# A graph network on one core: one sign product per sort turn, projection chunks one turn later, and the skip branch two blocks per pass

## Chip, cores and metric

The kernel runs on one core of one Trainium2 chip. The metric is the device time of one execution in microseconds. Three executions of the kernel before took 2580.02 us in the median (2578.28 to 2581.21).

## What is computed

There are 6250 nodes with 96 features and 106250 edges (`src`, `dst`; `dst` comes sorted, self loops included). Two layers follow each other, each behind a layer norm and a ReLU.

```python
def layer0(h, qW, kW, vW, src, dst):           # attention over the edges, 4 heads
    q, k, v = h[src] @ qW, h[dst] @ kW, h[dst] @ vW
    e = exp(clip(sum(q * k, per head), -10, 10))
    w = e / (segment_sum(e, src)[src] + 1e-8)
    return h + segment_sum(w * v, src)
def layer1(h, src, dst, W_gcn, b_gcn, W_lin, b_lin):   # graph convolution and a skip branch
    deg = segment_sum(1, dst with loops)
    agg = segment_sum((h @ W_gcn)[src] / sqrt(deg[src] * deg[dst]), dst)
    return mish(agg + b_gcn + h @ W_lin + b_lin)
h = relu(layernorm(x)); x = x + layer0(h, ...)
h = relu(layernorm(x)); x = x + layer1(h, ...)
```

## The kernel before

The kernel is written with explicit semaphores; each engine runs its own program in order. Nodes lie in NS = 50 blocks of 128. The execution has four stages.

**Sort (start to about 273 us).** The edges are sorted by `src`. Each of the 128 partitions ("lanes") holds 1024 keys. DVE first sorts inside the lanes, as a bitonic network of min and max pairs (`order`, L1132; a pair is the two instructions of L1153 and L1154). Then come seven turns, s = 0 to 6 on ACT and PE. In a turn, for each half h of the lane: ACT copies the keys to `plain` times a sign of +1 or -1 for each lane (L524, `signs[:, s]`); PE transposes them to `psA[h]` (L813); DVE copies part (L1185) and merges across lanes in s + 1 steps. In all turns but the last of them each step handles the descending and the ascending parts apart, with four instructions (L1192, L1193); PE transposes back to `psB[h]` (L818); ACT copies both halves to `keys[0]`, times the next sign (L529, `signs[:, s + 1]`, semaphore `s_signed`). Then DVE merges inside the lanes: one pair over the whole lane (step HALF, L1202), then nine steps for each half, and `s_lane[1][h]` frees the next turn's L524.

Between the turns, in `between(s)`, other work is placed on each engine. ACT and PE work out q, k and v in five chunks of ten blocks (`project_chunk`, L831, L843, L540 to L549), chunk s in turn s; ACT makes the activations of chunk s + 1 before it (`activate`, L584). The table `kv_table` is written from SP (`store_table`). Ahead of the turns ACT counts the keys above 49 bounds (`count_above`, L515), takes the layer norm's sums (L571, L575) and runs `activate(0)`. After turn 5 ACT copies `pair1`. DVE checks in `between(0)` whether `dst` is sorted (`disorder`, L1287 to L1295), then derives counts and tile data in turns 5 and 6. With these inputs the second sort (`sort(0)`) is not taken.

**Attention (about 285 to 1426 us).** 55 passes of 16 tiles of 128 edges; POOL gathers a row set of `kv_table` for each tile.

**Between the layers (to about 1482 us).** Layer norm, projection with `W_gcn` and the store of `g_table`.

**Convolution (about 1482 to 2544 us), then the end on DVE and ACT.** POOL gathers 832 rows of 128 edges (`gathers_by_row`, L478), four to a group, into a ring of 64. The edges are in `dst` order, and a tile is the part of one row that falls into one block of nodes, so a row that straddles two blocks is used by two tiles: 832 rows make 880 tiles, and the tile at a given row is the further ahead of it in number the more blocks are past. PE and DVE go over the tiles in 55 passes of four groups of four (`convolve`, L1052 and L1573): DVE makes one-hot matrices (L1369), PE multiplies (L1065) once `s_arrived` says that the rows a group needs are there, DVE adds to `sums` (L1385). ACT goes over the rows, not the tiles (`feeds`, L748): at each landing of four rows it copies the next indices (L563).

The skip branch lies inside these loops, one block of nodes to each of the first 50 passes. It passes through ACT, which does its parts only after its own wait for the rows of the same number:

```python
act.wait_ge(s_got[1][g], i * 64 + 64)
feed(1, i + 1, g)
if skip and g == 0: ... nc.scalar.copy(stage[...], H[... i ...]).then_inc(s_sstage, 1)   # L756
if skip and g == 2: ... nc.scalar.copy(hT[...], psA[0][...]).then_inc(s_shT, 1)          # L762
```

PE waits in pass i of the tiles for the first of these before its transpose (L1072, behind group 1) and for the second before its product (L1077, behind group 3). DVE takes the product up in the next pass (`skip_branch`, L1564, L1569).

## Time and profile before

| | |
|---|---|
| median of three executions | 2580.02 us |
| profiled execution, its time | 2580.77 us |
| profiled execution, its span | 2578.7 us |
| first turn of the sort to its end | 96 to 273 us |
| first to last gather of the convolution | 1482.5 to 2524.9 us |
| busy share of the span: PE, DVE, ACT, POOL | 57%, 62%, 25%, 65% |

The span is the time from the first to the last instruction on the core; 2.07 us of the execution's own time lie outside it. A busy share is a mean over stages with different limits, so the stages are read one by one.

### The profile page before, as it was taken

How to read it: one execution, taken by the hardware profiler on the slowest of the kernel's cores; microseconds unless marked ns; L12 is line 12 of the kernel's file. 1: busy time of each engine (PE TensorE's matmuls, PEld its weight loads, DVE VectorE, ACT ScalarE, POOL GpSimd, SP SyncE). 2: the span in 40 equal slices, each digit the busy share in tenths (PEclk: the TensorE clock that was granted, in tenths of full speed). 3: DMA queues.
4: the chain of work that ended last, by engine and by line, in shares of the span. 5: the costliest groups of instructions: out<-in, count | busy, mean ns of one | idle time of the engine just before them, and what ended most of it. 6: DMA issues, size and time to landing. Idle time of an engine off the chain costs nothing.

```text
span 2578.7 us, 42030 instructions
## 1 busy us (share of the span) xinstructions
PE 1479.4 (57%) x7690; PEld 1330.2 (52%) x7691; DVE 1606.0 (62%) x6612; ACT 644.1 (25%) x1926; POOL 1673.6 (65%) x1743
## 2 busy tenths in 40 slices
PE   0353588787778877877767544444444444444453
PEld 0232477787678867866766534433343343433342
DVE  9788677777777777777778644434433344334446
ACT  8742233333333333333322500000000000000003
POOL 0000577777777777777777177777777777777771
PEclk9965555656665566566677655555555555555555
DMA  1010222222222222222222111111111111111111
GB/s 55 16 46 16 85 76 76 76 76 76 76 76 76 76 76 76 76 77 76 78 79 78 53 39 39 40 39 39 39 40 39 40 39 39 40 39 40 39 39 45
DMA packets 93132, 144.79 MB, mean 56 GB/s; under 512 B 41920, under 2 KB 64768, under 8 KB 93088
## 3 DMA queue, kind: packets, MB, share of 16 engines
q0 software_dynamic: 69424, 128.86, 18.6%
q1 hardware_dynamic: 22672, 14.30, 1.8%
q10 hardware_dynamic: 992, 1.14, 0.1%
q8 instruction: 15, 0.25, 0.0%
q14 instruction: 29, 0.24, 0.0%
HBM read 133.14 MB, written 11.05 MB: 56 GB/s over the span
## 4 chain that ended last, share of the span: by engine, by line
POOL 37%; issue 26%; DVE 13%; DMA 8%; PE 7%; ACT 5%; DVEq 2%; POOLq 1%; SPq 0%; ACTq 0%
POOL arena L478 22%; POOL arena L460 15%; DMA arena<-kv_table,idx_ring 7%; DVE sums L1385 3%; PE psC L1065 2%; DVE arena L1153 2%; ACT G L515 2%; DVE arena L1154 2%; DVE hot_b L1403 1%; DMA arena<-g_table,idx_ring 1%; PE psB L843 1%; DVE low_hot L1408 1%; PE psC L952 1%; ACT H L584 1%; ACT H L575 1%
## 5 line engine op out<-in xcount | busy, mean ns | idle before, releaser
L460 POOL DMA_INDIRECT arena<-kv_table,idx_ring x880 | 863.4, 981 | 268.1 <-issue 258.3
L478 POOL DMA_INDIRECT arena<-g_table,idx_ring x832 | 789.1, 948 | 307.2 <-issue 251.1
L1385 DVE TENSOR_TENSOR sums<-sums,psC 128x100 f32 (+1 forms) x1760 | 440.9, 250 | 376.5 <-PE psC L1065 280.7
L1065 PE MATMUL psC<-arena,hot 128*128 x1760 | 419.0, 429 | 259.7 <-DVE sums L1385 126.2
L1065 PEld LDWEIGHTS psC<-arena,hot 128*128 128x128 f32 x1760 | 385.9, 330 | 296.0 <-issue 296.0
L952 PE MATMUL psC<-dst_i,hot 128*128 128x100 f32 x1760 | 391.4, 393 | 147.2 <-DVE dst_i L1456 147.1
L952 PEld LDWEIGHTS psC<-dst_i,hot 128*128 128x128 f32 x1760 | 342.0, 289 | 173.4 <-issue 150.2
L923 PE MATMUL psB<-Q,hotT 128*128 x1768 | 394.3, 398 | 26.6 <-DVE src_i L1420 24.4
L923 PEld LDWEIGHTS psB<-Q,hotT 128*128 128x128 f32 x1768 | 368.0, 307 | 40.8 <-issue 40.7
L1420 DVE TENSOR_TENSOR src_i<-psB,arena 128x384 f32<-128x384 f32 x220 | 122.5, 557 | 261.2 <-DMA arena<-kv_table,idx_ring 252.0
L563 ACT COPY idx_ring<-pair 128x4 int32 (+1 forms) x208 | 39.9, 193 | 971.5 <-DMA arena<-g_table,idx_ring 971.5
L1369 DVE TENSOR_SCALAR hot<-iota_n,key_l 128x128 f32<-128x128 f32 x880 | 201.4, 301 | 111.4 <-issue 103.2
L1408 DVE TENSOR_SCALAR low_hot<-iota_b,low_b 128x128 bf16<-128x128 bf16 x880 | 202.1, 269 | 0.0
L432 POOL DMA_INDIRECT rows<-list,tile_row_i x14 | 13.5, 966 | 273.6 <-DMA list<-arena 269.7
L1403 DVE TENSOR_SCALAR hot_b<-iota_b,key_l 128x128 bf16<-128x128 bf16 x880 | 174.9, 304 | 0.0
L642 ACT CAST hotT<-psA 128x512 f32<-128x512 bf16 x220 | 128.6, 585 | 144.5 <-PE psA L908 142.1
L635 ACT ACTIVATE dst_i<-src_i 128x16 f32<-128x16 f32 x220 | 47.4, 216 | 444.9 <-DVE src_i L1442 444.9
L1077 PE MATMUL psB<-gl_w,hT 96*128 96x96 f32 x100 | 36.3, 466 | 204.6 <-ACT hT L762 204.6
L651 ACT CAST hot<-hot_b 128x512 f32<-128x512 bf16 x222 | 137.9, 621 | 0.0
L1077 PEld LDWEIGHTS psB<-gl_w,hT 96*128 96x128 f32 x100 | 25.4, 315 | 214.7 <-ACT hT L762 214.7
L1153 DVE TENSOR_TENSOR arena<-arena 128x256 f32<-128x256 f32 (+4 forms) x314 | 124.4, 396 | 18.2 <-ACT arena L529 14.0
L908 PE MATMUL psA<-ident_b,hot_b 128*128 128x128 bf16 x888 | 129.0, 294 | 2.5 <-DVE hot_b L1369 2.5
(207 smaller groups left out, 1565.2 us busy)
## 6 DMA issues: line engine op xcount, KB each, us to landing
arena<-kv_table,idx_ring POOLq DMA_INDIRECT x880
arena<-g_table,idx_ring POOLq DMA_INDIRECT x832, 2.4
kv_table<-hot SPq DMA_DIRECT2D x10, 480.0 KB, 2.9
g_table<-G SPq DMA_DIRECT2D x10, 240.0 KB, 2.3
out_x<-arena SPq DMA_DIRECT2D x4, 480.0 KB
list<-pair ACTq DMA_DIRECT2D x1, 832.0 KB, 5.4
arena<-list SPq DMA_DIRECT2D x1, 768.0 KB, 4.5
list<-arena SPq DMA_DIRECT2D x2, 208.0 KB
```

The costliest lines, as they stand in the source:

```text
L460: nc.gpsimd.indirect_dma_start(out=got[:, n, :], out_offset=None, in_=table, in_offset=bass.IndirectOffsetOnAxis(ap=idx_ring[:, n:n + 1], ...
L478: nc.gpsimd.indirect_dma_start(out=ring[:, n, :], out_offset=None, in_=table, in_offset=bass.IndirectOffsetOnAxis(ap=idx_ring[:, n % TPI:n ...
L651: nc.scalar.copy(hot[:, place, :, :], hot_b[:, place, :, :]).then_inc(s_wide, 1)
L908: mm = nc.tensor.transpose(turned_hot[g % 2][:, j * P:(j + 1) * P], hot_b[:, g, j, :], ident_b[:])
L923: mm = nc.tensor.matmul(psB[p][:, j * D:(j + 1) * D], hotT[:, p, j * P:(j + 1) * P], Q[:, bass.ds(b, 1), :].rearrange("p a d -> p (a d)"), ...
L952: mm = nc.tensor.matmul(psC[p][:, j * MSG:(j + 1) * MSG], hot[:, g, j, :], msg[:, p, j, :], start=True, stop=True)
L1065: mm = nc.tensor.matmul(psC[p][:, j * D:(j + 1) * D], hot[:, g, j, :], row, start=True, stop=True)
L1153: c(nc.vector.tensor_tensor(least[1], lo[0], hi[0], ALU.min))
L1369: ins = nc.vector.tensor_scalar((hot if k else hot_b)[:, g, j, :], (iota_n if k else iota_b)[:], key_l[:, bass.ds(i * TPI + (off * GRP + j ...
L1385: nc.vector.tensor_tensor(at, at, psC[p][:, j * width:(j + 1) * width], ALU.add).then_inc(s_add[k], 1)
L1403: return nc.vector.tensor_scalar(hot_b[:, ahead, j, :], iota_b[:], key_l[:, bass.ds(i * TPI + ((g + 3) * GRP + j), 1)], None, ALU.is_equal)
L1408: return nc.vector.tensor_scalar(low_hot[:, j, :], iota_b[:], low_b[:, bass.ds(i * TPI + (g * GRP + j), 1)], None, ALU.is_equal)
```

## The change

- A product of neighbouring signs, `flips[:, s] = signs[:, s] * signs[:, s + 1]`, is made once. ACT multiplies `plain` with it, so the keys are in the sign of the next stage when they are merged across lanes. All merges are upward, with two instructions a step, and no sign is put on afterwards.
- ACT copies only the lower half back to `keys[0]` (`s_home`). DVE makes the step HALF from `keys[0]` and `psB[1]`, and PE waits for it (`s_halves`) before its `between(s)`.
- 11 of the 49 counts (HELD) and `activate(0)` move from ahead of turn 0 into `between(0)` on ACT. `project_chunk(n)` moves from turn n to turn n + 1 on ACT and PE, and the copies of `pair1` from turn 5 to turn 6.
- The skip branch does two blocks in each of the first 25 passes instead of one in each of 50; stage and turned copy follow each other at successive groups, on ACT, PE and DVE.

```diff
+    HELD = 11
+        flips = sb("flips", [P, ACROSS])
+        s_halves = [sem(f"halves_ordered{k}") for k in range(2)]
-        s_signed = [[sem(f"signs_on{k}{h}") for h in range(2)] for k in range(2)]
+        s_home = [sem(f"lower_half_home{k}") for k in range(2)]
@@ ACT sort_turns
-                                             scale=signs[:, s:s + 1]).then_inc(s_plain[k][h], 1)
-                    for h in range(2):
-                        cut = slice(h * HALF, (h + 1) * HALF)
-                        act.wait_ge(s_back[k][h], s + 1)
-                        nc.scalar.activation(keys[0][:, cut], psB[h][:, :], ACT.Copy,
-                                             scale=signs[:, s + 1:s + 2]).then_inc(s_signed[k][h], 1)
+                                             scale=flips[:, s:s + 1]).then_inc(s_plain[k][h], 1)
+                    act.wait_ge(s_back[k][0], s + 1)
+                    nc.scalar.copy(keys[0][:, 0:HALF], psB[0][:, :]).then_inc(s_home[k], 1)
                     between(s)
@@ ACT
-            count_above(0, src_i, range(NB // 4, NB))
+            count_above(0, src_i, range(NB // 4, NB - HELD))
             project_chunk = projection(0)
-            activate(0)
             def between(s):
+                if s == 0:
+                    count_above(0, src_i, range(NB - HELD, NB))
                 if s < len(CHUNKS):
-                    if s + 1 < len(CHUNKS):
-                        activate(s + 1)
-                    project_chunk(s, s == 0)
-                if s == len(CHUNKS):
+                    activate(s)
+                if 1 <= s <= len(CHUNKS):
+                    project_chunk(s - 1, s == 1)
+                if s == len(CHUNKS) + 1:
                     nc.scalar.copy(pair1[:, :, 0], dst_i[:])
@@ ACT feeds
-                    if skip and g == 0:
-                        if not first:
-                            act.wait_ge(s_sT, i)
+                    b = i * 2 + g // 2
+                    if skip and g % 2 == 0:
+                        if not (first and g == 0):
+                            act.wait_ge(s_sT, b)
-                    if skip and g == 2:
+                    if skip and g % 2 == 1:
-            with act.Fori(1, NS) as i:
+            with act.Fori(1, NS // 2) as i:
                 feeds(i, True)
-            with act.Fori(NS, ROWS // TPI - 1) as i:
+            with act.Fori(NS // 2, ROWS // TPI - 1) as i:
                 feeds(i, False)
@@ PE
                         mm.then_inc(s_back[k][h], 1)
+                    pe.wait_ge(s_halves[k], s + 1)
                     between(s)
             def between(s):
-                if s < len(CHUNKS):
-                    project_chunk(s, s == 0)
+                if 1 <= s <= len(CHUNKS):
+                    project_chunk(s - 1, s == 1)
@@ PE convolve: transpose behind groups 0 and 2 (was 1), product behind groups 1 and 3 (was 3)
-            with pe.Fori(1, NS) as i:
+            with pe.Fori(1, NS // 2) as i:
                 convolve(i, False, True)
@@ DVE sort
-                                if s < ACROSS:
-                                    order(source, to, TURNS << e, TURNS << s, True, after, upper)
-                                    after = order(source, to, TURNS << e, TURNS << s, False, 0, upper, done)
-                                else:
-                                    after = order(source, to, TURNS << e, 0, None, after, upper, done)
+                                after = order(source, to, TURNS << e, 0, None, after, upper, done)
-                        for h in range(2):
-                            dve.wait_ge(s_signed[k][h], s)
+                        dve.wait_ge(s_home[k], s)
+                        dve.wait_ge(s_back[k][1], s)
+                        c(nc.vector.tensor_tensor(keys[1][:, 0:HALF], keys[0][:, 0:HALF], psB[1][:, :], ALU.min))
+                        nc.vector.tensor_tensor(keys[1][:, HALF:LANE], keys[0][:, 0:HALF], psB[1][:, :], ALU.max
+                                                ).then_inc(s_halves[k], 1)
@@ DVE convolve
-                    if addend and g < 2 and not (first and g < 2):
-                        skip_branch(i - 1, g)
+                    if addend and not (first and g < 2):
+                        skip_branch(i * 2 + (g // 2 - 1), g % 2)
-            with dve.Fori(1, NS) as i:
+            with dve.Fori(1, NS // 2) as i:
```

## Rows read from the trace of the kernel before

**Rows 1.** The page's groups: operation, count, busy us, mean ns, idle before it.
```profile
L478 POOL DMA_INDIRECT arena<-g_table,idx_ring x832 | 789.1, 948 | 307.2 <-issue 251.1
```

**Rows 2.** Timeline of ACT around turns 0 and 1: start us, duration us.
```profile
89.52 0.97 ACT L515 ACTIVATE G<-src_i,bounds 128x832 bf16<-128x832 int32 x1
...
90.50 3.67 ACT L584 ACTIVATE H<-X,centre,rstd 128x96 f32<-128x96 f32 x10
94.07 1.32 ACT L524 ACTIVATE arena<-arena,signs 128x512 f32<-128x512 f32 x2
...
100.50 3.68 ACT L584 ACTIVATE H<-X,centre,rstd 128x96 f32<-128x96 f32 x10
104.08 0.41 ACT L540 COPY hT<-psA 96x128 f32<-96x128 f32 x2
...
114.67 1.34 ACT L524 ACTIVATE arena<-arena,signs 128x512 f32<-128x512 f32 x2
...
121.83 0.69 ACT L529 ACTIVATE arena<-psB,signs 128x512 f32<-128x512 f32 x1 [1.50 <-PE psB L818]
```

**Rows 3.** Timeline of DVE, turns 0 and 1; in brackets the idle time before.
```profile
80.50 0.42 DVE L1154 TENSOR_TENSOR arena<-arena 128x256 f32<-128x256 f32 x1
...
88.15 0.59 DVE L1295 CAST low_b<-arena 128x832 bf16<-128x832 int32 x1
96.11 0.42 DVE L1185 COPY arena<-psA 128x256 f32<-128x256 f32 x1 [7.37 <-PE psA L813]
...
100.69 0.69 DVE L1153 TENSOR_TENSOR arena<-arena 128x512 f32<-128x512 f32 x1 [2.00 <-ACT arena L529]
...
116.16 0.42 DVE L1185 COPY arena<-psA 128x256 f32<-128x256 f32 x1 [0.98 <-PE psA L813]
...
122.61 0.69 DVE L1153 TENSOR_TENSOR arena<-arena 128x512 f32<-128x512 f32 x1 [2.00 <-ACT arena L529]
```

**Rows 4.** Timeline of DVE, the start of turns 2, 3 and 4.
```profile
137.39 0.42 DVE L1185 COPY arena<-psA 128x256 f32<-128x256 f32 x1 [0.24 <-PE psA L813]
...
160.85 0.42 DVE L1185 COPY arena<-psA 128x256 f32<-128x256 f32 x1 [0.67 <-PE psA L813]
...
185.74 0.42 DVE L1185 COPY arena<-psA 128x256 f32<-128x256 f32 x1 [0.24 <-PE psA L813]
```

**Rows 5.** Timeline of DVE, one merge step of four instructions, one of two.
```profile
187.11 0.29 DVE L1153 TENSOR_TENSOR arena<-arena 128x128 f32<-128x128 f32 x1
...
188.04 0.29 DVE L1153 TENSOR_TENSOR arena<-arena 128x128 f32<-128x128 f32 x1
...
245.66 0.42 DVE L1153 TENSOR_TENSOR arena<-psA,arena 128x256 f32<-128x256 f32 x1
...
246.44 0.43 DVE L1153 TENSOR_TENSOR arena<-arena 128x256 f32<-128x256 f32 x1
```

**Rows 6.** Groups of DVE by shape, 0 to 480 us: count, busy us, mean ns.
```profile
L1153 DVE TENSOR_TENSOR arena<-arena 128x256 f32<-128x256 f32 x204 | 85.6, 419 | 3.0
...
L1153 DVE TENSOR_TENSOR arena<-psA,arena 128x256 f32<-128x256 f32 x2 | 0.8, 424 | 0.1
```

**Rows 7.** Waits from 1500 to 2480 us: in total, times, longest us.
```profile
ACT idx_ring L563 <- DMA arena<-g_table,idx_ring: 922.4, 195, 5.0
...
PEld psB L1077 <- ACT hT L762: 209.3, 41, 5.5
```

**Rows 8.** Timeline, PE at the last skip product, then the last gather.
```profile
2481.68 0.74 PE L1077 MATMUL psB<-gl_w,hT 96*128 96x96 f32 x2 [5.14 <-ACT hT L762]
...
2523.97 0.94 POOL L478 DMA_INDIRECT arena<-g_table,idx_ring  x1 [0.30 <-issue]
```

**Rows 9.** Stages: PE, PEld, DVE, ACT, POOL busy (count), clock, DMA share, GB/s.
```profile
2462.00:2482.00 20.00, 8.60 (x37) 7.59 (x36) 7.05 (x30) 1.13 (x6) 15.13 (x17) 0.59 0.16 39
...
2508.20:2519.90 11.70, 8.08 (x32) 7.13 (x32) 7.20 (x32) 0.00 (x0) 8.89 (x10) 0.50 0.16 38
```

**Rows 10.** Timeline, the first group of the convolution, then the stage after it.
```profile
1486.29 0.94 POOL L478 DMA_INDIRECT arena<-g_table,idx_ring  x1 [0.30 <-issue]
...
1488.86 2.02 PE L1065 MATMUL psC<-arena,hot 128*128 x8 [9.32 <-SPq L404]
...
1491.03 1.44 DVE L1385 TENSOR_TENSOR sums<-sums,psC 128x96 f32 x4 [1.79 <-PE psC L1065]
...
2543.77 1.16 DVE L1604 TENSOR_TENSOR arena<-sums,dinv 128x960 f32<-128x960 f32 x1 [0.23 <-DVE sums L1385]
```

More of the change, by code:

```diff
@@ L1066, in convolve @@
                     mm.then_inc(s_part[1], 1)
-                    if skip and g == 1:
-                        pe.wait_ge(s_sstage, i + 1)
-                        if not first:
-                            pe.wait_ge(s_shT, i)
+                    b = i * 2 + g // 2
+                    if skip and g % 2 == 0:
+                        pe.wait_ge(s_sstage, b + 1)
+                        if not (first and g == 0):
+                            pe.wait_ge(s_shT, b)
                         nc.tensor.transpose(psA[0][0:D, 0:P], stage[:, 0, 0, :], ident[:]).then_inc(s_sT, 1)
-                    if skip and g == 3:
-                        pe.wait_ge(s_shT, i + 1)
-                        if not first:
-                            pe.wait_ge(s_skip, i)
+                    if skip and g % 2 == 1:
+                        pe.wait_ge(s_shT, b + 1)
+                        if not (first and g == 1):
+                            pe.wait_ge(s_skip, b)
                         nc.tensor.matmul(psB[0][:, 0:D], hT[:, 0, :], gl_w[:, D:2 * D], start=True, stop=True
@@ L1080, in _ @@
             convolve(0, True, True)
-            with pe.Fori(1, NS) as i:
+            with pe.Fori(1, NS // 2) as i:
                 convolve(i, False, True)
-            with pe.Fori(NS, ITERS) as i:
+            with pe.Fori(NS // 2, ITERS) as i:
                 convolve(i, False, False)
@@ L1592, in _ @@
             skip_branch(NS - 1, 1)
-            with dve.Fori(NS, ITERS) as i:
+            with dve.Fori(NS // 2, ITERS) as i:
                 convolve(i, False, False)
```

13 lines of the change are left out of this document (8 added, 5 removed).

## The prediction

> **What bounds the kernel now.** I read the page first, then the chain that ended last, then a timeline of each engine at the two places that the change touches, and last the waits of the convolution. The page gives the kernel away as POOL's over most of its length: 832 gathers of 948 ns with 251.1 us of issue between them in the convolution, 1.25 us apart [rows 1], and a like stage in the attention. Neither number of gathers changes. What can change is what lies ahead of the first gather (the sort) and what lies behind the last one.
>
> In the sort the chain runs over ACT until the first turn: counts, `activate(0)` without a gap, then L524 at 94.07 [rows 2]. DVE had the first half ready at 80.50 + 0.42 = 80.9, was through with `disorder` at 88.15 + 0.59 = 88.74, and idled 7.37 us until 96.11 [rows 3]. From then on DVE is the engine of the sort, but it stands still twice a turn: 2.00 us while `psB` goes through PE and ACT [rows 3], and 0.98, 0.24, 0.67 and 0.24 us at the start of turns 1 to 4, where ACT was still in a projection chunk when the half was ready [rows 3, 4].
>
> In the convolution the reader is to see that PE is not held by the rows. ACT does its skip copies after its wait for the rows of the same number, 922.4 us of waits on the gathers, and PE waits for ACT's turned copy at L1077, 41 times and 209.3 us [rows 7]. So the skip branch ties pass i of the tiles to pass i of the rows, though the tiles could run ahead of the rows (880 against 832 at the end). The tie ends with block 49, whose product starts at 2481.68 [rows 8]. Five passes of tiles are left, and now PE and DVE run at their own pace, 11.7 us a pass against 20 us before [rows 9]. They end at 2543.77 - 0.23 = 2543.54 [rows 10], although the last gather was issued at 2523.97 [rows 8].
>
> **The change, part by part, the sort.**
>
> (a) The start of turn 0. Eleven counts at 90.50 - 89.52 = 0.98 us and `activate(0)` at 94.07 - 90.50 = 3.57 us leave the way to L524 [rows 2]: 10.8 + 3.6 = 14.4 us, so ACT would be free at 79.7 and now waits for DVE's half at 80.9. From L524 to DVE's copy it takes 96.11 - 94.07 = 2.04 us, so the turned half is there at 83.0, before DVE is through with `disorder` at 88.74. DVE's idle 7.37 us go whole [rows 3]. Gain 7.4 us. What is late next is DVE itself.
>
> (b) Upward merges. The six turns that had four instructions a step have 1 to 6 steps for each half, so 2 x 21 = 42 steps. A step of four took 188.04 - 187.11 = 0.93 us, one of two, with the same 512 elements a lane, takes 246.44 - 245.66 = 0.78 us [rows 5]. The last step of a row, whose successor waits for nothing, saves slightly less, so I take 0.14 us: 42 x 0.14 = 5.9 us. All lies on DVE, which is the path here. Bounds: 0.12 and 0.15 us a step, 5.0 to 6.3 us.
>
> (c) The way back. After DVE's last merge at 122.61 - 2.00 = 120.61 PE's transpose takes until ACT's copy at 121.83, 1.22 us, and that copy until DVE's 122.61, 0.78 us [rows 2, 3]. The second part is gone where DVE reads `psB[1]` itself. ACT's copy of the lower half remains, but it starts when the first half is turned back and lies beside the merges of the second half; in turn 0, where these are shortest (about 1.15 us), it ends about 0.4 us ahead of PE's second transpose. If that cover were gone it would cost 0.78 us once. Seven turns by 0.78 = 5.5 us. Two instructions a turn now read PSUM. The rows show no price for this: 424 ns against 419 for the same shape [rows 6]. I take zero; by those rows it is at most 14 x 0.01 = 0.1 us.
>
> Here the Trainium skill gives another number. Its page "VectorE: DVE Perf Modes", section on the TRN2 errata, gives VectorE a fixed 120 cycles for a PSUM source against 58 for an SBUF source at 0.96 GHz. By it the 14 reads would cost 0.065 us more each, 0.9 us in all, and the sort would gain 0.9 us less. The trace disagrees in its one like pair (424 against 419 ns).
>
> (d) The chunks one turn later. In turn 0 ACT now has counts and `activate(0)`. With (b) and (c), DVE starts its lane merges at 88.8 + 4.58 - 0.28 - 0.78 = 92.3 (4.58 is 100.69 - 96.11) and ends them 14.5 us later (100.69 to 116.16 - 0.98) at 106.8. ACT comes home from its copy at about 91.75, does 10.8 + 3.6 us of held work and reaches L524 at 106.1; 2.04 us later, at 108.2, DVE has its half: a new gap of 1.4 us where there was one of 0.98 [rows 2, 3]. In turns 1 to 4 ACT does `activate` and a chunk as before, 14.2 us from 100.50 to 114.67 [rows 2], but starts sooner against DVE, as only the lower half is copied home: 1.5 us ahead of DVE's lane merges in turn 1 and more in each later turn, against 0.2 us behind 100.69 before. PE's new wait `s_halves` ends 1.3 us after DVE starts (two instructions of L1153's 128x512 form, issued 0.6 us apart); behind it on PE stands the chunk's first transpose, and behind that ACT's copy L540, which ACT reaches only 3.6 us after its own start. So the chunk ends at most 12.7 us after DVE's start, 1.5 to 2 us more for L524 and PE make 14.5, about DVE's 14.5: the gaps of 0.24, 0.67 and 0.24 close. Net 1.15 - 0.4 = 0.75 us. Bounds: minus 1.5 us (each chunk late by half a microsecond) to 2.1 us (no gap at all).
>
> Moved at no cost: chunk 4, ten blocks without an `activate`, fits beside DVE's 14.5 us in turn 5 ahead of `columns_of`, which DVE wants after that turn's merges. The `pair1` copies, each about as long as a count, lie beside the last lane merges; the store of list1 that ACT issues after them is wanted only with list0, which waits for those merges. The ten stores of `kv_table` on SP come one turn later; the last is issued in turn 5, and the list0 stores queued behind it wait for the end of turn 6. POOL needs `kv_table` only after list0. If one of these covers failed it would cost at most a chunk's remainder, about 1 us. The product of the signs, one instruction on DVE, lies ahead of the loads of the edges.
>
> Sum of the sort: 7.4 + 5.9 + 5.5 + 0.75 = 19.5 us. Everything up to the convolution moves forward by it; the gathers of the attention follow on list0 as before.
>
> **The convolution.** (e) With two blocks a pass the tie ends after row pass 25 of 52. At that point 400 rows are in; a block of nodes takes 832 / 49 = 17 rows, so the tiles are 23 behind what they could be. At 11.7 us a pass against 20 they catch up within two to three passes, and then each group waits for its rows alone. The last group of tiles needs the last four rows, and the one before it the four before. So the end is: last gather at 2523.97, group's product 1488.86 - 1486.29 = 2.57 us later, the adds 1491.03 - 1488.86 = 2.17 us after that, 1.44 us long: 2530.15, against 2543.54 [rows 8, 10]. Gain 13.4 us. Bounds: 0 if the lag of the tiles stays, 13.4 if it is gone. In between, each group still owed when the last row lands costs 11.7 / 4 = 2.9 us. I take the upper end, as 5.0 us pass between landings and a group takes 2.9.
>
> In the first 25 passes there are more skip operations, but a pass has 20 us and busy times of 8.6 on PE, 7.1 on DVE and 1.1 on ACT [rows 9]; another block adds under 1.3 us to any of them. ACT's feeds stand behind the new waits (`s_sT` at group 1 and 3), which PE meets within one group's time of the landing before; the index they bring is wanted three landings later. I cost this at zero; its cover is those 15 us.
>
> **Sum.** 19.5 + 13.4 = 32.9 us. Against the profiled execution's own time: 2580.77 - 32.9 = 2547.9. That execution was 0.75 us over the median, so the forecast for the median is 2547.1; I say 2547.5.
>
> **The rivals.**
> 1. *The tail stays.* Something else than the skip branch (the adds on DVE, or a slot wait) keeps the tiles behind the rows until the end. For it: PE also waited for DVE's adds in those passes. Against: the pass takes 11.7 us where no skip block is in it, rows still coming [rows 9]. Then only the sort's 19.5 us count: 2561. Chance 7%.
> 2. *The sort gives a half.* ACT, with counts and chunks, stays the limit in each of turns 0 to 4: another 1.5 us lost a turn, 7 us in all. For it: ACT's and DVE's ends in turns 1 to 4 lie within a microsecond of each other. Against: ACT's earlier start. 2554.5. Chance 12%.
> 3. *The other side: gathers starve in the first half of the convolution.* ACT feeds the indices and has two more waits on PE in a pass. Were a feed late by more than its three landings, POOL would stop. It decides only from 33 / 25 = 1.3 us a pass, a pass of 21.3 us instead of 20; twice that gives 2613. Against it stand the busy times above. Chance 3%.
>
> **How the numbers follow.** The forecast's case has 78%, with its own range of 2543 to 2552 from the bounds of (b) to (e). The range 2542 to 2558 takes in rival 2 and leaves out rivals 1 and 3 and some of the first case. A measurement of this kernel tells about 0.2%, 5.2 us, from no change. Faster by over 0.2%: 0.95. Within it: 0.02. Slower: 0.03.
>
> **What would show each step.** (a) DVE's first copy from `psA` near 88.8 us. (b) Two instructions a step, 0.78 us apart. (c) DVE's idle before its HALF step 1.2 us instead of 2.00, with PE as its releaser. (d) Idle before L1185 near 1.4 us in turn 1 and none later. The first gather of the attention 19.5 us earlier. (e) From 500 us into the convolution PE waits for SP at L1065, no longer for ACT; DVE's last adds end 6.2 us after the start of the last gather. The prediction is wrong if POOL's gathers in the first 25 passes are more than 1.25 us apart, or if the tiles do not reach the rows.

## The result, and the profile after

The changed kernel took 2550.34 us, median of 4 executions (2546.33 to 2552.92), against 2580.05 us of the kernel before on the same chip. The ratio is 0.9884 (95% interval 0.9867 to 0.9901): 29.7 us less. The forecast was 2547.5 us, 32.6 us less. The profiled execution took 2552.92 us with a span of 2551.1 us, 27.6 us below the span of before.

To see where the gain arises I read the same nine moments out of every trace: the eight of this table, in us, and the end, ahead of which nothing changed (-0.03). The stage between two neighbours ran faster or slower by:

| stage, until | before | after | gain in it | forecast |
|---|---|---|---|---|
| DVE's first copy from `psA` in turn 0 | 96.11 | 88.81 | 7.30 | 7.4 |
| the tile table, behind the sort | 273.45 | 254.36 | 11.79 | 12.1 |
| first gather of the attention | 285.07 | 268.29 | -2.31 | 0 |
| last gather of the attention | 1415.27 | 1397.52 | 0.97 | 0 |
| `deg`, behind the attention | 1426.02 | 1410.41 | -2.14 | 0 |
| first gather of the convolution | 1482.52 | 1468.68 | -1.77 | 0 |
| last gather of the convolution | 2523.97 | 2508.52 | 1.61 | 0 |
| the scaling behind the last adds | 2543.77 | 2516.11 | 12.21 | 13.4 |

Both parts of the change did nearly what the sum said: 19.1 and 12.2 us, 1.6 us less than the forecast's 32.9. Another 3.6 us net went in stages for which the sum has no term: -2.3, +1.0, -2.1, -1.8 and +1.6.

The timeline of DVE in the sort: start us, duration us, in brackets the idle time before.
```profile
88.18 0.59 DVE L1300 CAST low_b<-arena 128x832 bf16<-128x832 int32 x1
88.81 0.42 DVE L1190 COPY arena<-psA 128x256 f32<-128x256 f32 x1
...
92.44 0.69 DVE L1201 TENSOR_TENSOR arena<-arena,psB 128x512 f32<-128x512 f32 x1 [1.29 <-PE psB L820]
93.04 0.68 DVE L1202 TENSOR_TENSOR arena<-arena,psB 128x512 f32<-128x512 f32 x1
...
107.99 0.42 DVE L1190 COPY arena<-psA 128x256 f32<-128x256 f32 x1 [1.07 <-PE psA L815]
```
The 7.37 us of idle time in [rows 3] are gone. The HALF step (L1201 and L1202) waits 1.29 us, for PE, where it waited 2.00 us for ACT. Turn 1 begins behind a gap of 1.07 us.

The groups of DVE by shape from 60 to 270 us say that this holds in all turns: count, busy us, mean ns, idle before.
```profile
L1158 DVE TENSOR_TENSOR arena<-arena 128x256 f32<-128x256 f32 x198 | 83.8, 423 | 3.9
L1159 DVE TENSOR_TENSOR arena<-arena 128x256 f32<-128x256 f32 x199 | 83.6, 420 | 0.0
...
L1190 DVE COPY arena<-psA 128x256 f32<-128x256 f32 x14 | 5.8, 416 | 1.1 <-PE psA L815 1.1
...
L1201 DVE TENSOR_TENSOR arena<-arena,psB 128x512 f32<-128x512 f32 x7 | 4.8, 688 | 9.0 <-PE psB L820 9.0
L1202 DVE TENSOR_TENSOR arena<-arena,psB 128x512 f32<-128x512 f32 x7 | 4.8, 680 | 0.0
...
L1158 DVE TENSOR_TENSOR arena<-arena 128x512 f32<-128x512 f32 x1 | 0.7, 693 | 0.0
```
L1190's idle time over all turns is 1.1 us, so the gaps of [rows 4] have closed. L1201 takes one operand from PSUM and lasts 688 ns; the same operation with both in SBUF lasts 693.

The waits of PE from 1960 to 2510 us: in total, times, longest.
```profile
PE psC L1068 <- SPq L407: 273.1, 95, 3.1
PE psC L1068 <- DVE sums L1390: 24.2, 12, 3.6
```
PE waits for the rows, which SP hands on, and no longer for ACT's turned copy as in [rows 7]. The end, on PE, POOL and DVE:
```profile
2506.18 2.02 PE L1068 MATMUL psC<-arena,hot 128*128 x8 [2.93 <-SPq L407]
2512.47 2.02 PE L1068 MATMUL psC<-arena,hot 128*128 x8 [4.27 <-SPq L407]
...
2507.27 0.94 POOL L481 DMA_INDIRECT arena<-g_table,idx_ring  x1 [0.31 <-issue]
2508.52 0.95 POOL L481 DMA_INDIRECT arena<-g_table,idx_ring  x1 [0.30 <-issue]
...
2514.63 1.44 DVE L1390 TENSOR_TENSOR sums<-sums,psC 128x96 f32 x4 [4.74 <-PE psC L1068]
2516.11 1.16 DVE L1609 TENSOR_TENSOR arena<-sums,dinv 128x960 f32<-128x960 f32 x1
```
The tiles have caught up with the rows: the scaling (L1604 in [rows 10]) starts 7.59 us behind the last gather's start, where it was 19.80. The product starts 12.47 - 8.52 = 3.95 us behind that gather, not 2.57 us as in [rows 8, 10].

### The profile page after: what moved, and what is told of

Same layout as the page of the kernel before. It is cut to its first block, busy times and chain, and to the rows that moved or that the text cites. A ratio compares the mean times of both kernels' runs of the same rounds, so it can differ in the third digit from the quotient of the medians.

```text
span 2551.1 us, 42071 instructions
## 1 busy us (share of the span) xinstructions
PE 1500.5 (59%) x7690; PEld 1333.1 (52%) x7691; DVE 1602.9 (63%) x6529; ACT 643.6 (25%) x1919; POOL 1670.9 (65%) x1743
## 4 chain that ended last, share of the span: by engine, by line
POOL 38%; issue 25%; DVE 18%; DMA 9%; PE 4%; ACT 2%; DVEq 1%; POOLq 1%; SPq 0%; ACTq 0%
POOL arena L481 24%; POOL arena L463 15%; DMA arena<-kv_table,idx_ring 8%; DVE arena L1158 4%; DVE arena L1159 4%; DVE sums L1390 3%; DVE hot_b L1408 1%; DMA arena<-g_table,idx_ring 1%; PE psC L1068 1%; DVE low_hot L1413 1%; PE psC L955 1%; DVE dst_i L1461 1%; PE psB L926 1%; DVE src_i L1442 1%; PE psB L1027 0%
## 5 line engine op out<-in xcount | busy, mean ns | idle before, releaser
L1068 PE MATMUL psC<-arena,hot 128*128 x1760 | 441.2, 433 | 440.6 <-SPq L407 327.0
L435 POOL DMA_INDIRECT rows<-list,tile_row_i x14 | 13.4, 955 | 254.5 <-DMA list<-arena 250.6
L1461 DVE TENSOR_TENSOR dst_i<-arena,dst_i 128x384 f32<-128x384 f32 x220 | 121.1, 551 | 0.0
L1442 DVE TENSOR_REDUCE src_i<-src_i 128x16 f32<-128x384 f32 x220 | 120.2, 546 | 0.0
L946 PE MATMUL psD<-bkt_hot,low_hot 128*128 128x50 bf16 x880 | 75.1, 214 | 74.7 <-DVE low_hot L1413 74.1
```

What stands on the lines that cost most here:

```text
L1068: mm = nc.tensor.matmul(psC[p][:, j * D:(j + 1) * D], hot[:, g, j, :], row, start=True, stop=True)
L1442: nc.vector.tensor_reduce(score[:, p, :], prod.rearrange("p t (h d) -> p (t h) d", d=DH), AX.X, ALU.add).then_inc(s_red, 1)
L1461: nc.vector.tensor_tensor(msg[:, p, :, 0:D].rearrange("p t (h d) -> p t h d", h=HEADS), rows4[:, :, D:2 * D].rearrange("p t (h d) -> p t h ...
```

## Experiments

Times are medians; each ratio is to the kernel before on the same chip. "Stage" is always the stage of the table above.

**1 to 3. One part alone.** e1 has the old sort and the new skip branch; e2 the new sort and the old skip branch; e3 only moves 11 counts, `activate(0)`, the chunks and the copies of `pair1`. Each is built from the hunks of the diff ahead of the prediction, the others left as before.

> Only the skip branch is changed (two blocks in each of the first 25 passes), on the kernel before. My theory (the tie to the rows ends early, the tiles reach the rows, the last group is late by one landing only): 12 to 13.4 us faster than before, with DVE's last adds 6 to 7.6 us behind the start of the last gather. Rival (the tail is a limit of DVE and PE and stays): no change, the last adds 19.6 us behind the last gather.

> All of the sort's changes, the skip branch as before. My theory: the sort ends 19 us sooner and nothing behind it gives it back, 19 us faster. Rival (what lies between the sort and the first gather, and between the layers, gives some back each time): 14 to 16 us faster, with the sort itself still ending 19 us sooner. The tail of the convolution stays 19.6 us behind the last gather.

> On the kernel before, only the work placed between the turns is moved: 11 counts and the first activations into turn 0, each projection chunk one turn later, the pair copies into turn 6. Signs, four-instruction steps and both copies home stay. Theory: the first turn starts at 88.8 instead of 96.1 us (7.4 us), and since ACT here comes home no sooner, the idle before the next turn is 1 to 2 us in turn 1 and stays near 0.5 us in turns 2 to 5: 6 to 7 us faster in all. Rival (the moves themselves cost, the gain came from the other edits): under 3 us.

e1: 2565.0 us, ratio 0.9945 (0.9932 to 0.9959); the tail gained 11.84 us, and the whole 15.5 where 12 to 13.4 were expected. e2: 2560.27 us, 0.9928 (0.9914 to 0.9941); the sort ended 254.04, 19.4 us sooner, and the tail gained nothing (-0.18). e3: 2574.93 us, 0.9977 (0.9968 to 0.9986); turn 0 began at 88.29, 7.8 us sooner, and 0.6 us of it were given back until the sort's end. The whole gained 5.6 us where 6 to 7 were expected, as the attention stage, whose code is that of before, was 1.7 us longer. On DVE's timeline of e3 one reads why the sort gave some back: the way back is still 2.00 us, and the gap ahead of turn 1 is 1.51 us.
```profile
92.88 0.69 DVE L1155 TENSOR_TENSOR arena<-arena 128x512 f32<-128x512 f32 x1 [2.00 <-ACT arena L530]
...
108.87 0.42 DVE L1187 COPY arena<-psA 128x256 f32<-128x256 f32 x1 [1.51 <-PE psA L815]
```
The parts live in different stages and each gives there nearly what it gives in the whole. As whole times they give 15.5 and 20.3 us, in sum 35.8 and more than the 29.7 of the change. Most of the difference is one stage: between the layers e1 gained 1.9 us and e2 3.7, and the change lost 1.8 (the account of the prediction says why). So e2's 20.3 us do not show that nothing gives the sort's gain back, as its theory had it: the handover to the attention lost 2.4 us there, as in the change, and the stage between the layers made up for it.

**4. Upward merges alone.** The flips and the two-instruction steps, with both halves copied home by ACT and nothing moved. Of the edit only the merge steps are shown.

```diff
-                                if s < ACROSS:
-                                    order(source, to, TURNS << e, TURNS << s, True, after, upper)
-                                    after = order(source, to, TURNS << e, TURNS << s, False, 0, upper, done)
-                                else:
-                                    after = order(source, to, TURNS << e, 0, None, after, upper, done)
+                                after = order(source, to, TURNS << e, 0, None, after, upper, done)
```

> On the kernel before, only the sign product and the upward merges: two instructions a step instead of four, both halves still copied home by ACT, nothing moved. Theory: 42 steps by 0.14 us, the sort ends 5.9 us sooner, less what waits for ACT's chunks, which do not get shorter but start with the way home: 5 to 6 us faster. Rival (the step is limited by the elements, not the instructions): under 2 us.

2568.87 us, ratio 0.995 (0.9936 to 0.9963). The sort ended at 267.27, 6.2 us sooner, for 5.9 forecast; 0.25 us of it lie ahead of turn 0. But the whole was 11.7 us faster, outside the theory's 5 to 6: the attention stage, whose code was that of before, took 1124.0 us and not 1130.2. That made experiment 9 necessary.

**5. The ties moved to the other end.** Two skip blocks a pass as in the change, but in passes 25 to 49, so that their number and work are the change's and only the end of the tie is that of before. The loops of PE are shown; those of ACT and DVE are changed alike.

```diff
-                    b = i * 2 + g // 2
+                    b = i * 2 - NS + g // 2
...
-            convolve(0, True, True)
+            convolve(0, True, False)
             with pe.Fori(1, NS // 2) as i:
+                convolve(i, False, False)
+            convolve(NS // 2, False, True, True)
+            with pe.Fori(NS // 2 + 1, NS) as i:
                 convolve(i, False, True)
-            with pe.Fori(NS // 2, ITERS) as i:
+            with pe.Fori(NS, ITERS) as i:
```

> The changed kernel, but its two skip blocks a pass lie in passes 25 to 49 instead of 0 to 24; same instructions, same amount a pass. My theory (what matters is when the last tie to the rows ends): the tiles are again behind at the end and the tail comes back, DVE's last adds 18 to 20 us behind the last gather's start, 12 us slower than the changed kernel, so about 17 us faster than before. Rival (the doubled or halved number of passes with skip work matters): as the changed kernel, 29 us faster than before.

2569.38 us, ratio 0.9955 (0.9939 to 0.9972). The tail was 25.16 us where 18 to 20 were expected, and PE's waits from 1960 to 2510 us are for ACT again:
```profile
PE psB L1083 <- ACT hT L764: 88.0, 50, 2.1
PE psA L1078 <- ACT stage L758: 70.0, 26, 23.1
```
So two blocks a pass do not remove the tail; an early end of the tie does. That the tail is 5.4 us longer than before's 19.80 fits where the last tie hangs: here the turned copy comes at the landing of group 3, before at that of group 2, and landings are 5.0 us apart. No run here isolates this.

**6. Eight counts held instead of eleven** (`HELD = 8`), for the gap of turn 1.

> The changed kernel with 8 counts held for turn 0 instead of 11. ACT reaches the first sign product 2.9 us later, at 82.8 us, which DVE's own work until 88.7 covers, and is through with turn 0's work 2.9 us sooner: DVE's idle of 1.07 us ahead of turn 1 goes. Theory: the sort ends 1.0 to 1.1 us sooner, about 1 us faster than the changed kernel, within the spread of its executions. Rival (ACT is late for turn 0 already): turn 0 starts later than 88.8.

2546.5 us, ratio 0.9871 (0.9855 to 0.9888). The gap is gone, DVE copies from `psA` at 106.96 and not at 107.99, turn 0 still begins at 88.93, and the sort ends 0.9 us sooner. The medians' 3.8 us are not clear of noise, as the intervals of the two ratios overlap, and in the profiled executions they hold more than the gap: this time `deg` did not lose its 2.1 us, and the stage between the layers was 2.3 us shorter.

**7. One more gather behind the last.** A row into an unused tile, so the last row that counts is not the last transfer.

```diff
+                nc.gpsimd.indirect_dma_start(
+                    out=stage[:, 1, 0, :], out_offset=None, in_=table,
+                    in_offset=bass.IndirectOffsetOnAxis(ap=idx_ring[:, TPI - 1:TPI], axis=0)).then_inc(s_more, 16)
+                pool.wait_ge(s_more, 16)
```

> The changed kernel with one more gather at the end of the convolution, into a tile that nobody reads, to see the last needed gather's landing when it is not the last. In the changed kernel the last group's product starts 3.95 us behind the last gather's start, others 2.57 to 2.66. Theory A (a gather's landing is late when none follows it): the product starts 2.6 us behind the needed one, 1.3 us sooner. Theory B (the landing is late by the wait on code loading or by chance): it stays at 3.9 us.

2547.46 us, ratio 0.9874 (0.9857 to 0.989). The timelines of POOL and PE:
```profile
2504.69 0.94 POOL L482 DMA_INDIRECT arena<-g_table,idx_ring  x1 [0.30 <-issue]
2505.94 0.94 POOL L489 DMA_INDIRECT stage<-g_table,idx_ring  x1 [0.30 <-issue]
...
2508.62 2.02 PE L1073 MATMUL psC<-arena,hot 128*128 x8 [4.20 <-SPq L408]
```
Still 3.93 us with another gather behind it. So it does not matter that nothing follows. The landings say more. For the last gather but one and for the last of the changed kernel, and then for the added gather here, the view of their line has:
```profile
L481 POOL DMA_INDIRECT arena<-g_table,idx_ring x1: 945/945/945, 2507.3 to 2507.3; - x1
DMA to landing us min/median/max: 3.4/3.4/3.4
...
L481 POOL DMA_INDIRECT arena<-g_table,idx_ring x1: 946/946/946, 2508.5 to 2508.5; - x1
DMA to landing us min/median/max: 3.7/3.7/3.7
...
L489 POOL DMA_INDIRECT stage<-g_table,idx_ring x1: 944/944/944, 2505.9 to 2505.9; - x1
DMA to landing us min/median/max: 3.9/3.9/3.9
```
The median of all 832 is 2.4 us. In every one of the 14 traces, that of the kernel before too, it is the same two gathers that land late, after 3.4 to 3.6 and 3.7 to 3.9 us. They are the ones that fetch padding: 106250 edges fill 830 rows of 128 and 10 places more, so the last row but one has 118 padding indices and the last row nothing else, all pointing at one row of `g_table`. The added gather takes its indices from the column that the last row used. That many fetches of one row are what is slow is thus likely, but no run here changes the padding; and the last group's release waits for it.

**8. A longer jump.** DVE jumps over the second sort's code to get from the sort to the attention. 83 one-column memsets in the jumped-over branch, not executed, change only how far.

```diff
             with dve.If(unsorted > 0):
                 v = Chain(dve, s_vf)
                 dve.wait_ge(s_list0, 32)
+                for _ in range(83):
+                    nc.vector.memset(spread[:, 0:1], 0.0)
```

> The changed kernel with 83 more DVE instructions inside the second sort, which is jumped over and never runs, so the jump is about as much longer as the change made it shorter. Theory (the 2.3 us lost between the sort and the first gather of the attention is DVE's wait for its own code after the jump, and depends on where the code lies): the idle of 7.86 and 1.5 us around the jump changes, towards 6.5 and 0 if the code lies well. Rival (it is contention of the loads and gathers there): the idle stays at 7.86 and 1.5 us.

2541.4 us, ratio 0.9853 (0.9836 to 0.9869). DVE at the jump, first of the changed kernel, then of this one:
```profile
264.73 0.07 DVE L1357 MEMSET partner<- 128x16 int32 x1 [7.86 <-issue]
...
266.82 0.29 DVE L1368 TENSOR_TENSOR key_l<-key_l,node_i 128x128 f32<-128x128 f32 x1 [1.50 <-issue]
```
```profile
264.68 0.07 DVE L1359 MEMSET partner<- 128x16 int32 x1 [7.67 <-issue]
266.06 0.69 DVE L1367 TENSOR_SCALAR partner<-psA 128x512 int32<-128x512 int32 x1 [0.44 <-PE psA L903]
```
DVE stands for 7.9 us with nothing that the profile names (6.56 us in the kernel before), and in the changed kernel for 1.50 us a second time. Instructions that never ran took the second one away, and 1.66 of the 2.31 us with it. All ten kernels with the whole new sort stand 7.2 to 7.9 us; the eight of them without the memsets have the second stall, of 1.47 to 1.64 us, and the two with them do not. It is not the length of the jump as such: experiment 4's kernel lacks the same 84 instructions of the branch and stands 6.32 us, once. What decides seems to be where the code comes to lie, which fits that DVE fetches code there; that it is contention falls for the second stall. The Trainium skill, "Runtime: NRT & Kernel Launch", section on instruction fetch mechanics, says that a taken branch to a target outside the fetched window waits for a DMA fetch; the trace agrees in kind. Its packets of kind "instruction" on queue q14 fit both stalls, though the trace does not say for which engine they are: from the sort's end to DVE's next instruction there is 1 before and in experiment 4, and there are 2 in the changed kernel and here; in the 16 us from the sort's end there are 4 in the changed kernel and 3 here. And the attention stage was again 6.0 us shorter, with its code unchanged.

**9. What the attention's 6 us are.** Between 300 and 1270 us the group of gathers has, in the changed kernel, in experiment 4 and in experiment 8:
```profile
L463 POOL DMA_INDIRECT arena<-kv_table,idx_ring x753 | 740.7, 984 | 229.4 <-issue 220.9 <-DVE dst_i L1461 7.9 <-ACT idx_ring L563 0.6
```
```profile
L461 POOL DMA_INDIRECT arena<-kv_table,idx_ring x758 | 739.9, 976 | 230.9 <-issue 227.6 <-ACT idx_ring L563 3.0 <-DVE dst_i L1453 0.3
```
```profile
L463 POOL DMA_INDIRECT arena<-kv_table,idx_ring x757 | 739.8, 977 | 230.6 <-issue 229.4 <-ACT idx_ring L563 1.2
```
The mean gather is 8 ns shorter in the two with the short stage, and 880 times 7.5 ns are 6.6 us. The clock does not explain it: 0.59 before and after, 0.65 and 0.56 in those two. Gather by gather most last 0.95 us and some up to 1.27. The timelines of POOL and DVE of the changed kernel show where the long ones stand:
```profile
401.37 1.24 POOL L463 DMA_INDIRECT arena<-kv_table,idx_ring  x1 [0.30 <-issue]
402.92 0.94 POOL L463 DMA_INDIRECT arena<-kv_table,idx_ring  x1 [0.30 <-issue]
...
406.70 0.95 POOL L463 DMA_INDIRECT arena<-kv_table,idx_ring  x1 [0.30 <-issue]
...
401.25 0.55 DVE L1461 TENSOR_TENSOR dst_i<-arena,dst_i 128x384 f32<-128x384 f32 x1
...
406.11 0.56 DVE L1461 TENSOR_TENSOR dst_i<-arena,dst_i 128x384 f32<-128x384 f32 x1
```
DVE's message product reads two operands in SBUF. At 401.25 it ran as a gather began, and that gather took 1.24 us. At 406.11 it fell into the end of one gather and the pause, and the next took 0.95. I sorted all 188 products of this window by how long after the latest gather's start they began, and added up what the gathers beside them, that one and the next, took over 1.90 us:

| product begins after the gather's start by | number | lost in each, us |
|---|---|---|
| up to 0.7 us | 45 | 0.00 |
| 0.8 us | 32 | 0.13 |
| 0.9 us | 23 | 0.15 |
| 1.0 us | 44 | 0.16 |
| 1.1 us | 44 | 0.29 |

That is 26.8 us lost; 27.4 in the kernel before, 21.3 and 22.3 in experiments 4 and 8, where only three products each fell 1.1 us late. (The expectations below give 190 products and 27.2, 22.9 and 21.8 us; the traces have 188 and these sums.) The same trace names what lengthens a gather: of the 129 that took over 1.02 us, 128 began while this product ran, whereas the gathers that began during DVE's additions to `sums` (126) or its product from `psB` (49), each with one operand in PSUM, or during its reduction (97) took 0.95 us in the mean. Two kernels test it: one issues the product ahead of the last two of the group's one-hots, one puts four small memsets ahead of it.

```diff
-                    for j in range(GRP):
-                        ins = one_hot(j)
-                    ins.then_inc(s_hot[0], 1)
+                    one_hot(0)
+                    one_hot(1)
                     dve.wait_ge(s_exp, G0 + 1)
                     nc.vector.tensor_tensor(
...
                         ALU.mult).then_inc(s_msg, 1)
+                    one_hot(2)
+                    one_hot(3).then_inc(s_hot[0], 1)
```

> The changed kernel with one thing moved in the attention stage: VectorE's message product (128x384 float, both operands in SBUF, 0.55 us) is issued ahead of the last two of the group's four one-hots instead of behind all four, so it starts some 0.3 to 0.5 us sooner. Three kernels ran this stage in 1129.2 to 1130.2 us and two in 1124 us with the same attention code. Theory A: what differs is where this product falls against the gathers that GpSimd writes every 1.25 us. A gather that would start while the product runs is held until it ends: in the changed kernel, between 300 and 1270 us, a product that starts up to 0.75 us after a gather's start costs nothing, one 1.1 us after it 0.30 us, and 190 products cost 27.2 us (22.9 and 21.8 us in the two kernels with the short stage). Started 0.3 us sooner, nearly all products end before the next gather: the long gathers (1.07 to 1.27 us instead of 0.95) go, the mean gather falls from 984 ns to about 955, and the stage from 1129.2 us to 1100 to 1110; the median to about 2525. Theory B: the long gathers have another cause (the transfers, or code fetched by GpSimd), and the stage stays at 1124 to 1130 us, the median at 2545 to 2552. Theory C: the later one-hots reach TensorE and ScalarE too late and the index copy of ScalarE, which releases the gathers, slips: the stage gets longer than 1130 us.

```diff
+                    for f in range(4):
+                        nc.vector.memset(spread[:, f * GPI + g:f * GPI + g + 1], 0.0)
                     dve.wait_ge(s_exp, G0 + 1)
```

> The changed kernel with four one-column memsets ahead of each message product of the attention stage (a scratch tile, nothing else changes), so the product starts some 0.2 to 0.4 us later. Theory A (a gather whose turn comes while this product runs is held until it ends): more products start 1.1 to 1.25 us after a gather's start, where one costs 0.3 to 0.5 us, so long gathers get longer, up to 1.4 us, and the stage rises from 1129.2 us to 1140 to 1170. Shifted past 1.25 us, a product would find its gather already begun; those products would cost nothing, so a shift of 0.4 us gives less harm than one of 0.2. Theory B (another cause of the long gathers): the stage stays at 1124 to 1130 us, since VectorE has over 1 us of idle time in each group of four gathers.

Earlier: 2533.45 us, ratio 0.9817 (0.98 to 0.9833). The stage took 1115.6 us, 13.6 less than in the changed kernel (the 14.6 of experiment 10's expectation are against the kernel before), the mean gather 965 ns, and the loss fell from 26.8 to 12.0 us. What was left sat in 38 products that still began 1.1 us or more after a gather's start. Theory A had the mechanism but too much of it (955 ns, 1110 us at most). Later: 2552.46 us, 0.9895 (0.9879 to 0.9912). The stage took 1132.6 us, 3.3 more, below the 1140 that theory A gave, and eight kernels with the attention code of before lie between 1129.2 and 1131.9, so by its time this run decides nothing. Its gathers do say something: 46 products now began 1.2 us after a gather's start and cost 0.34 us each, but the products cost no more in all, 24.7 us. What was added came from elsewhere: of 129 gathers over 1.02 us 86 began during the product and 42 during `bkt_hot`, another operation of DVE with two operands in SBUF (128x200 bf16), where the changed kernel has none.

**10. The best of it.** The product ahead of all four one-hots, and eight counts held (the expectation calls them chunk positions; they are the counts of experiment 6).

```diff
-    HELD = 11
+    HELD = 8
...
-                    for j in range(GRP):
-                        ins = one_hot(j)
-                    ins.then_inc(s_hot[0], 1)
                     dve.wait_ge(s_exp, G0 + 1)
                     nc.vector.tensor_tensor(
...
                         ALU.mult).then_inc(s_msg, 1)
+                    for j in range(GRP):
+                        ins = one_hot(j)
+                    ins.then_inc(s_hot[0], 1)
```

> The changed kernel with the message product ahead of all four one-hots (0.3 us sooner than ahead of the last two) and eight chunk positions held for the bucket turn's end instead of eleven. With the product ahead of two, 38 of 191 products still started 1.1 to 1.2 us after a gather's start and cost 0.29 to 0.37 us each, 12.6 us between 300 and 1270 us, and the stage was 14.6 us shorter than in the changed kernel. Theory A (a product that runs when a gather's turn comes holds it): 0.3 us sooner, these start 0.8 us after it and cost nothing, so the mean gather falls from 965 ns to about 950 and the stage by another 10 to 14 us, to about 1103; with 0.9 us from the held positions the median is 2518 to 2524. Theory B: what is left is not the product's, and the median is 2531 to 2534. Theory C: the product now waits for ScalarE's exponentials, which end some 0.5 us behind VectorE's clip, and holds the one-hots behind it; the stage gains nothing further or loses.

The same with experiment 8's memsets in the branch that is jumped over:

> The kernel of the run before with the 83 one-column memsets put into the branch of the second sort, which lengthen the code that is jumped over and are not executed. In the changed kernel they were followed by 6.0 us less in the attention stage and 1.7 us less between the sort and the first gather. Theory A: the 6.0 us were where the message product fell against the gathers; with the product ahead of the one-hots there is nothing left of them to gain, and what stays is 0 to 2 us at the handover: the median is 0 to 2 us under that of the run before. Theory B: the 6.0 us came with the code's length as such, and the attention stage is again 5 to 6 us shorter.

2530.22 us, ratio 0.9788 (0.9774 to 0.9801), and 2529.46 us, ratio 0.9787 (0.9773 to 0.98); the kernel before took 2585.49 us on that chip, so the ratios are what to compare. By them the first is 0.9788 / 0.9884 = 0.990 of the changed kernel. Its mean gather fell to 957 ns and the stage to 1110.3 us, 19.0 less than in the changed kernel; the second's was 1110.7 us. Theory A was right in kind and too large again: 950 ns and 1103 us, a further 10 to 14 us of the stage, of which 5.4 came. The length of the jump no longer moves the attention, as theory A said. It gave 1.2 us at the handover in the profiled runs, too little for the medians. On POOL's and DVE's timelines a product now begins inside a gather that has begun, and here neither gets longer by 0.05 us:
```profile
401.17 0.99 POOL L463 DMA_INDIRECT arena<-kv_table,idx_ring  x1 [0.30 <-issue]
402.46 0.95 POOL L463 DMA_INDIRECT arena<-kv_table,idx_ring  x1 [0.30 <-issue]
...
401.42 0.55 DVE L1458 TENSOR_TENSOR dst_i<-arena,dst_i 128x384 f32<-128x384 f32 x1
```
It is not quite free: over all 191 products between 300 and 1270 us the two gathers beside each took 5.7 us over their 1.90, 0.03 us at each of the 103 products that began 0.3 us into a gather. Such a product ends before the next gather begins, and the one-hots run there instead; how much of the 0.03 us is theirs is open.

The Trainium skill, "SBUF — State Buffer", the section on the two sides, says that VectorE and GpSimd share a port pair as an exclusive lock, which a VectorE operation with two SBUF inputs takes against a GpSimd operation that reads SBUF, and that whoever starts first keeps it to the end. The trace agrees in kind for a product that runs when a gather begins, and gives a smaller size: by the rule the gather of 401.37 would wait for the product's end, 401.25 + 0.55 - 401.37 = 0.43 us, and it took 1.24 - 0.95 = 0.29 us more. It does not agree for a product that begins inside a gather: by the rule it would wait for the gather's end, 402.16 - 401.42 = 0.74 us, and it starts back to back with DVE's operation before it.

## Why the prediction was right, and by how much not

(a) *Start of turn 0.* Right: 88.81 us for "near 88.8", and with the moves alone 88.29.

(b) *Upward merges.* Right: 6.2 us at the sort's end in experiment 4, 5.9 of them behind its first copy from `psA`, for 5.9, within the bounds of 5.0 to 6.3.

(c) *The way back.* The mechanism is right and the size was 10% high: the wait fell from 2.00 to 1.29 us, 7 x 0.71 = 5.0 us for 5.5. The 0.78 us counted ACT's copy whole, but DVE's HALF step begins slightly later behind PE's transpose than ACT's copy did. That PSUM costs nothing more was right: 688 ns against 693. The 0.9 us that the figures of the Trainium skill's page "VectorE: DVE Perf Modes" gave are not there.

(d) *Chunks one turn later.* The gaps came as forecast: a new one of 1.07 us in turn 1 for 1.4, the later ones gone. The gain, 2.13 - 1.07 = 1.06 us for 0.75, is less firm: in experiment 1, whose sort is the old one, these gaps are 0.30 and 0.31 us and not 2.13 in sum, so against that kernel the move gained nothing. Experiment 3 has the gap without (b) and (c), 1.51 us, and experiment 6 without the gap gains 0.9 us.

The sort's sum was 19.5 and is 19.1 us.

(e) *The tail.* The mechanism is shown by experiments 1, 2 and 5: whether the tiles catch up is set by where the tie ends. The size was 1.2 us high, 12.2 for 13.4. The term that was mis-sized is the 2.57 us from a group's last gather to its product, which was read off the first group. It is 2.66 us for the last group but one and 3.95 for the last, with or without another gather behind it. The kernel before has it too (experiment 7): its last gather landed 3.7 us after its start, so the term could have been read there.

*Rival 2* (the sort gives a half) and *rival 1* (the tail stays) fall with these rows, *rival 3* with the gathers, 947 ns and as dense as before; their stage even got 1.6 us shorter.

What the prediction did not have is "everything up to the convolution moves forward by it". It moved forward by 19.1 us at the sort's end and by 13.8 at the convolution's first gather: three stages between lost 2.3, 2.1 and 1.8 us and the attention gained 1.0.

The 2.3 us went at DVE's jump over the second sort: 1.3 us more of the first stall and 1.5 of a second one (which experiment 8 takes away), less 0.5 us, since in the kernel before the first gather only followed right behind POOL's gathers of the list. The stage is unchanged in experiments 1, 3 and 4, so the loss comes with the whole new sort's code, but not with the upward merges alone. The 2.1 us went behind the last attention gather; in experiments 2, 5 and 6, with the same sort, this stage lost nothing, so it is no part of the change's, and I did not follow it further.

The 1.8 us went between the layers, where this stage took between 52.7 and 58.3 us in the 14 kernels. What differs is mostly how long TensorE ran at the lower of its two clocks towards the stage's end. There, 12 products of 96x96 took 1.48 us before, at a granted clock of 1.00 (2.4 GHz), and 2.71 us in the changed kernel, at 0.50 (1.2 GHz):
```profile
1462.17 2.71 PE L1027 MATMUL psB<-gl_w,hotT 96*128 96x96 f32 x12
```
The windows of the two stretches, with the columns of [rows 9], first of the changed kernel, then of the kernel before:
```profile
1462.17:1464.88 2.71, 2.71 (x14) 2.71 (x14) 0.66 (x1) 0.37 (x1) 0.00 (x0) 0.50 0.16 45
```
```profile
1477.23:1478.71 1.48, 1.48 (x16) 1.48 (x15) 0.66 (x1) 0.37 (x1) 0.00 (x0) 1.00 0.41 113
```
Only the two kernels with the longest stage, this one and experiment 5's (both 58.3 us), have the 2.71 us; the other twelve have 1.48. The products ahead of these follow suit: eight of them took 1.86 us in the changed kernel and 1.03 us in experiment 2, with the shortest stage but one:
```profile
1460.10 1.86 PE L1027 MATMUL psB<-gl_w,hotT 96*128 96x96 f32 x8
...
1456.06 1.03 PE L1026 MATMUL psB<-gl_w,hotT 96*128 96x96 f32 x8
```
The granted clock was 0.50 during the first and 1.00 during the second. Over the last 50 products TensorE was busy for 13.5 us in the changed kernel, 12.4 before and 8.6 in experiment 2, and the first gather follows their end by 3.8 us in all 14 kernels. So the clock sets most of this stage's spread. Why it was high at that moment in one run and not in the other stays open.

That the total came out so near is thus in part luck. The terms of the sum were short by 1.6 us, and stages without a term moved by up to 2.3 us each, in both directions. The same change with 83 instructions more that never run took 2541.4 us (experiment 8), below the stated range. The median's gain, 29.7 us, lies between the profile's 27.6 and the forecast; the profiled execution was the longest of its four.

## What to carry to other kernels

A tie between two queues matters by where it ends: the same work, done early, leaves the follower time to catch up while the producer still sets the pace. When a stage moves although nobody changed it, compare the durations of its bounding instruction one by one, and not only the mean: here a phase between two engines was worth 6 us by luck and, once seen, 19 us by moving two lines. Sums over stages should allow some microseconds for jumps, phases and the clock between them. A term for the end of a loop is to be read at the end of a loop: here the last rows were padding and landed over 1 us later than the others.

## What the runs showed of the hardware

- A GpSimd gather that begins while VectorE runs a 128x384 float operation on two SBUF operands takes up to 1.27 us, otherwise 0.95: 128 of the changed kernel's 129 gathers over 1.02 us between 300 and 1270 us. Those that began during an operation with one operand in PSUM, or during a reduction, took 0.95 us in the mean. The 128x384 operation that begins 0.3 us into a gather is not delayed itself (0.55 us), and the two gathers beside it took 0.03 us more.
- VectorE's jump over a long branch cost 6.3 to 7.9 us without a named wait, and in eight kernels a second stall of 1.5 to 1.6 us, which instructions that were never executed took away in two others.
- The 128x512 min of two operands takes 688 ns with one of them in PSUM and 693 with both in SBUF.
- Of the convolution's 832 gathers the last two, whose indices are padding almost or altogether, landed after 3.4 to 3.6 and 3.7 to 3.9 us in all 14 traces, against a median of 2.4 to 2.5 us.
- Eight 96x96 float products took 1.03 us at the higher clock (2.4 GHz) and 1.86 us at the lower (1.2 GHz), and for how long the lower one held made most of the difference between 52.7 and 58.3 us for one stage.
